# Slot and block numbers as contiguous rows, and a third edge pass that gathers one row per edge and makes exponential and product per step

## The chip, the cores and the metric

One core of a Trainium2 chip runs the whole program in one launch. The metric is the device time of an execution in microseconds; the profile is one execution recorded by the hardware profiler, and its span runs from the first to the last instruction.

## What is computed

Four graph layers over 12500 nodes of 96 features and 200000 edges, sorted by destination. Each layer normalises and rectifies x, gathers the row of each edge's source, sums per destination, multiplies by a small matrix and adds to x:

```python
h = relu(layernorm(x))
# 0: agg[n] = sum over edges of h[src] * weight;          x += [h, agg] @ W.T + b
# 1: agg[n] = sum of relu(h[src] + edge_attr @ We + be);  x += relu(batchnorm(relu((h + agg) @ W1 + b1) @ W2 + b2))
# 2: m = relu(h[src]) + 1e-7
#    a = exp(m - max) / sum(exp(m - max)) per destination and feature;  x += (h + sum(a * m)) @ W + b
# 3: attention: e = leaky(a_src[src] + a_dst[dst]), softmax per destination, sum of (h @ W)[src] * alpha; tanh
```

In layer 2 the maximum cancels, so the kernel sums exp(m) and m * exp(m) per destination and divides at the end.

## The kernel before

Nodes lie in 98 blocks of 128, edges in 1563 tiles of 128. A tile is worked on once for each block that it touches; one such piece is a step, and there are 1664 steps (208 times 8). In a step a 128x128 one-hot matrix `sel` (edge to node in the block, VectorE) is multiplied by the tile's rows (TensorE), and VectorE adds the product to the block's accumulator in SBUF.

Each layer has an edge pass. Before it the node values are written to a table in DRAM (`tab`, L382). GpSimd then gathers one tile after another by an indirect DMA into a ring of slots (`ering`, L445). The ring has 32 slots, in the third pass 16, as its rows are twice as wide: its table `A2` holds exp(m) and m * exp(m) side by side, made for all nodes ahead of the pass (ScalarE L735 and L737, VectorE L1027), so that its step sums 192 columns straight from the gathered rows.

SyncE (`follow_tiles`, L353) waits for gathered tiles, passes them on in fours and gives slots back to GpSimd when a tile's last step is done. ScalarE (`follow_steps`, L668) turns tiles into steps for the other engines.

Which block and which slot a step uses is read into engine registers, eight steps at a time. The numbers lie as pairs (block, slot) in `rec`, one row of SBUF. VectorE loads eight blocks with a stride of two (`load_blocks`, L929, passes one and three) or sixteen words in a row (`load_blocks_and_slots`, L933, passes two and four). TensorE loads eight slots with a stride of two (L502, passes one and four); for the narrow ring of the third pass there is a row of its own with slots modulo 16 (L500).

`pipelined` (L287) writes the order of each engine's queue: every stage has a lag in steps, and at each position the engine issues stage by stage. In the third pass VectorE runs one_hot at lag 0 and add at lag 2. In the attention pass (layer 3) it runs raw_logits (L1063), leaky (L1072), tile_max (L1077), old_max (L1084), new_max (L1090), shifted (L1095) and add_scaled (L1107, lag 12), TensorE turn_logits (L574), spread_max (L579) and sum_tile (L585, lag 10; its register load stands ahead of every eighth).

## Time and profile before

| | us |
|---|---|
| runs: median (lowest, highest) of 3 | 9320.62 (9312.39, 9324.18) |
| the profiled execution | 9318.11 |
| its span | 9316.3 |

| engine | busy us | share of the span |
|---|---|---|
| TensorE | 5954.9 | 64% |
| VectorE | 5883.8 | 63% |
| ScalarE | 2003.1 | 22% |
| GpSimd | 6082.7 | 65% |

The shares are means over stages with different limits, so the stages have to be read one by one. Register loads run on an engine's sequencer (written PEldq, DVEq, ACTq) and aren't counted as busy: the engine behind one shows idle time put down to "issue".

### The profile page before, as it was taken

The numbers are of one execution on the slowest core, as the hardware profiler recorded it, in microseconds if no ns is written. First come the engines' busy times: TensorE is split into PE (matmuls) and PEld (weight loads), VectorE is DVE, ScalarE is ACT, GpSimd is POOL, SyncE is SP. The second block draws the span as 40 slices with busy tenths as digits, with TensorE's granted clock in tenths as the row PEclk, the third lists the DMA queues.
The fourth block names the chain that finished last, engine by engine and source line by source line (L and its number), as shares of the span: only waits on it lengthen the run. The fifth ranks groups of instructions, "written<-read, shape, count | busy, mean of one in ns | idle before, by whom it ended". The sixth has DMA issues, their size and how long they took to land.

```text
span 9316.3 us, 180075 instructions
## 1 busy us (share of the span) xinstructions
PE 5954.9 (64%) x19234; PEld 4241.3 (46%) x19235; DVE 5883.8 (63%) x22501; ACT 2003.1 (22%) x6528; POOL 6082.7 (65%) x6313
## 2 busy tenths in 40 slices
PE   4777777777555655553455555555577676666765
PEld 2444444445444444443344444443455555555554
DVE  5555555556666666667544444446788888888888
ACT  0000000003222222223000000000344444444444
POOL 5777777772777777771677777775255555555553
PEclk6555555555555555556556666665555555555555
DMA  4334343432333333330322222221211111111111
GB/s 98 95 95 96 95 96 95 96 94 54 81 82 81 82 81 81 81 81 7 106 79 79 79 79 79 79 79 47 58 31 31 31 31 31 31 31 31 31 31 41
DMA packets 930242, 625.82 MB, mean 67 GB/s; under 512 B 733705, under 2 KB 829371, under 8 KB 930076
## 3 DMA queue, kind: packets, MB, share of 16 engines
q0 software_dynamic: 225904, 387.83, 17.7%
q10 hardware_dynamic: 519168, 191.00, 7.8%
q1 hardware_dynamic: 185132, 46.62, 2.3%
q14 instruction: 31, 0.25, 0.0%
q8 instruction: 7, 0.11, 0.0%
HBM read 513.13 MB, written 111.68 MB: 67 GB/s over the span
## 4 chain that ended last, share of the span: by engine, by line
POOL 41%; issue 29%; DVE 12%; PE 8%; DVEq 5%; DMA 3%; POOLq 1%; ACT 1%; SPq 0%; ACTq 0%
POOL gathered_rows L445 41%; DMA gathered_rows<-table,staged_index 3%; PE PS L585 2%; DVE new_max L1090 2%; PE PS L579 2%; DVEq L1063 2%; DVE old_max L1084 1%; PE PS L563 1%; DVE R L1107 1%; DVE work L1063 1%; DVE tile_max L1077 1%; DVEq L933 1%; DVEq L1084 1%; PE PS L514 1%; DVEq L1107 1%
## 5 line engine op out<-in xcount | busy, mean ns | idle before, releaser
L445 POOL DMA_INDIRECT gathered_rows<-table,staged_index x6252 | 5977.9, 956 | 2975.9 <-issue 1816.2
L563 PE MATMUL PS<-gathered_rows,work 128*128 x6656 | 2077.2, 473 | 1434.6 <-ACTq L673 630.5
L563 PEld LDWEIGHTS PS<-gathered_rows,work 128*128 128x128 f32 x6656 | 1615.8, 306 | 2250.0 <-issue 2232.0
L968 DVE TENSOR_TENSOR R<-R,PS 128x96 f32 (+1 forms) x4992 | 1431.9, 287 | 1199.1 <-PE PS L563 1066.6
L563 PE MATMUL PS<-work 128*128 128x96 f32 x3328 | 1169.4, 475 | 818.6 <-ACT work L707 803.3
L563 PEld LDWEIGHTS PS<-work 128*128 128x128 f32 x3328 | 833.3, 311 | 1154.8 <-ACT work L707 1095.1
L585 PE MATMUL PS<-gathered_rows,work 128*128 x3328 | 1033.2, 412 | 478.0 <-issue 444.3
L945 DVE TENSOR_SCALAR work<-iota,dst_in_block 128x128 f32<-128x128 f32 x3328 | 985.8, 296 | 420.7 <-issue 420.7
L585 PEld LDWEIGHTS PS<-gathered_rows,work 128*128 128x128 f32 x3328 | 854.7, 316 | 713.4 <-issue 713.4
L960 DVE TENSOR_TENSOR work<-gathered_rows,R 128x96 f32<-128x96 f32 x1664 | 433.0, 260 | 694.3 <-ACTq L673 687.1
L942 DVE TENSOR_SCALAR work<-iota,dst_in_block,weight_of_step 128x128 f32<-128x128 f32 x1664 | 612.9, 372 | 407.5 <-issue 407.5
L707 ACT ACTIVATE work<-work 128x96 f32<-128x96 f32 x1664 | 470.4, 283 | 1506.3 <-DVE work L960 1433.7
L755 ACT ACTIVATE rescale<-old_max,new_max 128x1 f32<-128x1 f32 x1664 | 488.3, 293 | 1133.5 <-DVE new_max L1090 1124.4
L579 PE MATMUL PS<-ident,new_max 128*128 128x128 f32 x1664 | 544.6, 429 | 267.0 <-DVE new_max L1090 255.6
L1107 DVE SCALAR_TENSOR_TENSOR R<-R,rescale,PS 128x97 f32 x1664 | 518.2, 311 | 285.8 <-PE PS L585 285.0
L746 ACT ACTIVATE off_block<-iota,dst_in_block 128x128 bf16<-128x128 f32 x1664 | 648.0, 390 | 184.0 <-issue 150.7
L551 PE MATMUL PS<-R 128*128 128x384 f32 x832 | 646.1, 880 | 1.2 <-DVE w4x L875 1.0
L1063 DVE SCALAR_TENSOR_TENSOR work<-off_block,gathered_rows,R 128x128 f32<-128x128 bf16 x1664 | 575.0, 346 | 29.6 <-ACT off_block L746 1.5
L574 PE MATMUL PS<-ident,work 128*128 128x128 f32 x1664 | 548.1, 431 | 54.7 <-DVE work L1072 32.4
L646 ACT COPY work<-R 128x96 f32 (+1 forms) x294 | 69.8, 266 | 2082.5 <-POOL R L435 2010.4
L1084 DVE SCALAR_TENSOR_TENSOR old_max<-new_max,weight_of_step,run_max 128x1 f32<-128x1 f32 x1664 | 360.6, 217 | 164.8 <-issue 164.4
L643 ACT COPY work<-R 128x96 f32 (+1 forms) x98 | 26.2, 267 | 2026.4 <-DVE R L968 1985.6
(158 smaller groups left out, 4514.4 us busy)
## 6 DMA issues: line engine op xcount, KB each, us to landing
gathered_rows<-table,staged_index POOLq DMA_INDIRECT x6252, 2.4
edge_products<-R ACTq DMA_DIRECT2D x416, 192.0 KB, 2.2
R<-edge_products ACTq DMA_DIRECT2D x1664, 48.0 KB
R<-in_eaT ACTq DMA_DIRECT2D x416, 64.0 KB
staged_index<-src_of_tile SPq DMA_DIRECT2D x784, 4.0 KB
table<-R SPq DMA_DIRECT2D x14, 672.0 KB, 4.3
table<-R SPq DMA_DIRECT2D x7, 1344.0 KB, 10.0
R<-ad_dram SPq DMA_DIRECT2D x1, 6272.0 KB, 19.3
```

What stands on the lines that cost most here:

```text
L445: pool.indirect_dma_start(ering[L][:, k, 0:W], None, tab[L], bass.IndirectOffsetOnAxis(ap=ib[:, k:k + 1], axis=0)).then_inc(gat[k], 16)
L551: pe.matmul(PS[:, 4 + q, 0:4 * D], eaq[:, q, :], wquad, start=True, stop=True).then_inc(ea_mm, 1)
L563: pe.matmul(PS[:, k % 4, 0:W], sel[:, k % 4, :], rhs, start=True, stop=True).then_inc(summed[L], 1)
L574: pe.transpose(half_bank(0, j), logit[:, j % 8, :], ident[:, :]).then_inc(psa, 1)
L579: pe.transpose(half_bank(2, j), ln_[:, j:j + 1].broadcast_to([P, P]), ident[:, :]).then_inc(psc, 1)
L585: pe.matmul(PS[:, 4 + k % 4, 0:D + 1], sel[:, k % 4, :], rows_of_slot(3, k, D + 1), start=True, stop=True)\
L746: act.activation(zb[:, k % 8, :], iota[:, :], ACT.Abs, bias=dstl[:, bass.DynSlice(g * RING + k, 1)], scale=BIG).then_inc(z_rdy, 1)
L942: dve.tensor_scalar(sel[:, k % 4, :], iota[:, :], dstl[:, bass.DynSlice(s, 1)], wst[:, bass.DynSlice(s, 1)], ALU.is_equal, ALU.mult).then_ ...
L945: dve.tensor_scalar(sel[:, k % 4, :], iota[:, :], dstl[:, bass.DynSlice(s, 1)], None, ALU.is_equal).then_inc(sel_rdy, 1)
L968: dve.tensor_tensor(ab, ab, PS[:, k % 4, 0:W], ALU.add).then_inc(added, 1)
L1063: dve.scalar_tensor_tensor(out=raw[:, k % 4, :], in0=zb[:, k % 8, :], scalar=ering[3][:, bass.DynSlice(slot, 1), D + 1:D + 2].rearrange("p ...
L1107: dve.scalar_tensor_tensor(out=ab, in0=ab, scalar=fac[:, k:k + 1], in1=PS[:, 4 + k % 4, 0:D + 1], op0=ALU.mult, op1=ALU.add).then_inc(adde ...
```

## The change

Blocks and slots get a contiguous row each, and the row of slots modulo 16 goes. VectorE's one load of sixteen words becomes two of eight. The third pass gathers the rectified row alone, with 32 slots. ScalarE makes the exponential of a step's tile and VectorE the product, into a ring of four (`ewk`), and TensorE sums from there; VectorE's add moves from lag 2 to lag 3. The passes over all nodes that made exponential and product go, and with them VectorE's wait for the written table ahead of the clearing of its accumulators. SyncE frees a slot on the product in place of the sum.

```diff
-SLOTS = (32, 32, 16, 32)
+SLOTS = (32, 32, 32, 32)
-        tab = [... for i, w in enumerate((D, D, 2 * D, D + 2))]
+        tab = [... for i, w in enumerate((D, D, D, D + 2))]
-        t1_row, slot16_row = (R[0:1, M0 + i * SW:M0 + (i + 1) * SW].bitcast(I32) for i in range(2))
+        t1_row = R[0:1, M0:M0 + SW].bitcast(I32)
+        ewk = work[:, 0:8 * D].rearrange("p (r f) -> p r f", r=4)
-        rec = rows_of[0:1, :].rearrange("p (s two) -> p s two", two=2)
+        block_of_step, slot32_of_step = rows_of[0:1, 0:SW], rows_of[0:1, SW:2 * SW]
-        slot16_of_step = rows_of[64:65, 0:SW]
@@ sync @@
-            for t, r in ((t1_of_step, t1_row), (slot16_of_step, slot16_row), (done_of_tile, last_row.bitcast(I32))):
+            for t, r in ((t1_of_step, t1_row), (done_of_tile, last_row.bitcast(I32))):
-            used = (summed[0], pre_rdy, summed[2], summed[3])
+            used = (summed[0], pre_rdy, em_rdy, summed[3])
-                vals = (H, H, A2, A3)[L]
+                vals = (H, H, H, A3)[L]
@@ tensor @@
                 s = g * RING + k
-                if L == 2:
-                    pe.load(slots[k:k + HALF], slot16_of_step[:, bass.DynSlice(s, HALF)])
-                else:
-                    pe.load(slots[k:k + HALF], rec[:, bass.DynSlice(s, HALF), 1:2].rearrange("p s a -> p (s a)"))
+                pe.load(slots[k:k + HALF], slot32_of_step[:, bass.DynSlice(s, HALF)])
                 def sum_tile(g, k):
-                    if k % HALF == 0 and L != 1:
+                    if k % HALF == 0 and L == 0:
                         load_slots(L, g, k)
+                    elif L == 2:
+                        pe.wait_ge(em_rdy, g * RING + (k + 1))
+                        rhs = ewk[:, k % 4, :]
@@ scalar @@
-                link(act.activation(H[:, cut(c), :], H[:, cut(c), :], ACT.Relu))
-
-                act.activation(A2[:, cut(c), 0:D], H[:, cut(c), :], ACT.Exp, bias=col[:, 3:4]).then_inc(h_new, 1)
-            pipelined(act, (0, follow_steps(2)))
+                act.activation(H[:, cut(c), :], H[:, cut(c), :], ACT.Relu).then_inc(tab_ready[2], 1)
+
+            def exponent(g, k):
+                if k % HALF == 0:
+                    act.load(sregs[k:k + HALF], slot32_of_step[:, bass.DynSlice(g * RING + k, HALF)])
+                slot = act.snap(sregs[k], min_val=0, max_val=SLOTS[2] - 1)
+                act.wait_ge(sel_rdy, g * RING + (2 * STEPS + k + 1))
+                act.activation(ewk[:, k % 4, 0:D], ering[2][:, bass.DynSlice(slot, 1), :].rearrange("p a f -> p (a f)"),
+                               ACT.Exp, bias=col[:, 3:4]).then_inc(exp_rdy, 1)
+
+            pipelined(act, (0, follow_steps(2)), (0, exponent))
@@ vector @@
-                dve.tensor_copy(rec[:, i * q:(i + 1) * q, 0:1].rearrange("p s a -> p (s a)"), b)
+                dve.tensor_copy(block_of_step[:, i * q:(i + 1) * q], b)
-            dve.tensor_scalar(rec[:, :, 1:2].rearrange("p s a -> p (s a)"), t_int, 31, None, ALU.bitwise_and)
-            dve.tensor_scalar(slot16_row, t_int, 15, None, ALU.bitwise_and)
+            dve.tensor_scalar(slot32_of_step, t_int, 31, None, ALU.bitwise_and)
             def load_blocks(g, k):
-                dve.load(regs[k:k + HALF], rec[:, bass.DynSlice(g * RING + k, HALF), 0:1].rearrange("p s a -> p (s a)"))
+                dve.load(regs[k:k + HALF], block_of_step[:, bass.DynSlice(g * RING + k, HALF)])
 
             def load_blocks_and_slots(g, k):
-                both = [r for j in range(k, k + HALF) for r in (regs[j], slots[j])]
-                dve.load(both, rec[:, bass.DynSlice(g * RING + k, HALF), :].rearrange("p s a -> p (s a)"))
+                load_blocks(g, k)
+                dve.load(slots[k:k + HALF], slot32_of_step[:, bass.DynSlice(g * RING + k, HALF)])
+                def product(g, k):
+                    slot = dve.snap(slots[k], min_val=0, max_val=SLOTS[2] - 1)
+                    dve.wait_ge(exp_rdy, g * RING + (k + 1))
+                    dve.scalar_tensor_tensor(out=ewk[:, k % 4, D:2 * D],
+                                             in0=ering[2][:, bass.DynSlice(slot, 1), :].rearrange("p a f -> p (a f)"),
+                                             scalar=SOFT_EPS, in1=ewk[:, k % 4, 0:D], op0=ALU.add, op1=ALU.mult).then_inc(em_rdy, 1)
-                    pipelined(dve, (0, one_hot), (2, add), load=load_blocks)
+                    pipelined(dve, (0, one_hot), (1, product), (3, add), load=load_blocks_and_slots)
-            def exp_times(c):
-                dve.wait_ge(h_new, c + 1)
-                dve.scalar_tensor_tensor(out=A2[:, cut(c), D:2 * D], in0=H[:, cut(c), :], scalar=SOFT_EPS, in1=A2[:, cut(c), 0:D],
-                                         op0=ALU.add, op1=ALU.mult).then_inc(tab_ready[2], 1)
-
-            lagged(CH, (0, lambda c: scale(2, c)), (2, exp_times))
-            dve.wait_ge(tab_wr[2], 16 * CH)
+            for c in range(CH):
+                scale(2, c)
             steps(2)
```

Waits on the number of placed rows and on `h_new` are lowered to match.

## Rows read from the trace of the kernel before

**Rows 1.** Windows: stretch, length us, then busy us (count) of PE, PEld, DVE, ACT, POOL.

```profile
122.00:2115.00 1993.00, 1512.12 (x4258) 980.04 (x4258) 1055.41 (x3779) 7.93 (x40) 1489.03 (x1563) 0.51 0.39 94
...
2248.00:4215.00 1967.00, 1164.29 (x3312) 829.28 (x3312) 1195.58 (x4968) 468.11 (x1656) 1487.63 (x1563) 0.50 0.36 81
...
4468.00:6435.00 1967.00, 1126.47 (x3328) 832.00 (x3328) 947.92 (x3330) 0.00 (x0) 1483.00 (x1556) 0.61 0.29 78
...
6712.00:9317.00 2605.00, 1782.06 (x6656) 1301.16 (x6656) 2108.93 (x9176) 1275.85 (x4168) 1503.55 (x1555) 0.53 0.16 33
...
6900.00:9200.00 2300.00, 1603.86 (x5994) 1171.63 (x5994) 1868.98 (x8245) 1140.44 (x3751) 1366.28 (x1412) 0.53 0.15 31
```

**Rows 2.** Line L445: gathers of second, third, last pass: ns min/median/max, first, last start.

```profile
L445 POOL DMA_INDIRECT gathered_rows<-table,staged_index x1551: 941/945/1032, 2259.2 to 4204.0; - x194
...
L445 POOL DMA_INDIRECT gathered_rows<-table,staged_index x1549: 942/947/1009, 4480.2 to 6419.0; - x194
...
L445 POOL DMA_INDIRECT gathered_rows<-table,staged_index x1412: 939/947/1130, 6900.2 to 9198.0; - x177
```

**Rows 3.** Waits, 6900 to 9200: us in total, times, longest us.

```profile
DVE R L1107 <- PE PS L585: 255.2, 187, 1.4
...
DVE old_max L1084 <- issue: 149.4, 188, 0.9
```

**Rows 4.** Timeline in the last pass: start us, us, engine line op [idle before <-releaser].

```profile
8006.20 0.69 PE L579 MATMUL PS<-ident,new_max 128*128 128x128 f32 x2 [1.06 <-DVE new_max L1090]
...
8008.46 0.14 DVE L1090 TENSOR_TENSOR new_max<-tile_max,old_max 128x1 f32<-128x1 f32 x1
...
8009.03 0.74 PE L585 MATMUL PS<-gathered_rows,work 128*128 x2 [2.14 <-issue]
...
8009.94 0.32 DVE L1107 SCALAR_TENSOR_TENSOR R<-R,rescale,PS 128x97 f32 x1 [1.33 <-PE PS L585]
```

**Rows 5.** Register loads by line, whole run: ns min/median/max, first, last start.

```profile
L502 PEldq TENSOR_LOAD <-rows_of_step x416: 1921/1927/2295, 120.6 to 9269.4; - x139
...
L500 PEldq TENSOR_LOAD <-rows_of_step x208: 587/591/794, 4348.5 to 6424.8; - x104
...
L933 DVEq TENSOR_LOAD <-rows_of_step x416: 1096/1101/1137, 2240.4 to 9255.5; - x139
...
L713 ACTq TENSOR_LOAD <-rows_of_step x208: 542/553/569, 2242.2 to 4197.3; - x104
...
L671 ACTq TENSOR_LOAD <-rows_of_step x1664: 272/285/1001, 114.2 to 9260.2; - x185
```

**Rows 6.** Timeline ahead of the third pass.

```profile
4419.19 4.49 DVE L847 TENSOR_TENSOR R<-R,ln_rstd 128x1344 f32<-128x1344 f32 x3
...
4458.81 0.96 POOL L445 DMA_INDIRECT gathered_rows<-table,staged_index  x1 [216.47 <-DMA table<-R]
...
4468.84 9.81 POOL L445 DMA_INDIRECT gathered_rows<-table,staged_index  x1 [0.30 <-issue]
...
4469.86 7.90 DVE L973 MEMSET R<- 128x9408 f32 x1 [1.91 <-issue]
```

**Rows 7.** Timeline ahead of the first pass.

```profile
99.89 10.37 DVE L847 TENSOR_TENSOR R<-R,ln_rstd 128x1344 f32<-128x1344 f32 x7
...
122.65 8.34 POOL L445 DMA_INDIRECT gathered_rows<-table,staged_index  x1 [45.04 <-DMA table<-R]
```

**Rows 8.** Groups by line: third pass, then second pass; xcount | busy us, mean ns.

```profile
L968 DVE TENSOR_TENSOR R<-R,PS 128x192 f32 x1442 | 510.4, 354 | 544.4 <-PE PS L563 485.9
...
L945 DVE TENSOR_SCALAR work<-iota,dst_in_block 128x128 f32<-128x128 f32 x1442 | 419.5, 291 | 342.5 <-issue 342.5
...
L960 DVE TENSOR_TENSOR work<-gathered_rows,R 128x96 f32<-128x96 f32 x1439 | 374.5, 260 | 596.5 <-ACTq L673 589.8 <-issue 4.0
...
L707 ACT ACTIVATE work<-work 128x96 f32<-128x96 f32 x1439 | 406.8, 283 | 1291.2 <-DVE work L960 1227.3 <-issue 64.0
```

**Rows 9.** Timeline of the set-up.

```profile
44.53 1.02 DVE L799 TENSOR_SCALAR R<-R 1x1664 int32<-1x1664 int32 x1
```

More of the change, by code:

```diff
@@ L71, in sem @@
             return ctx.enter_context(nc.semaphore(name))
-        tab = [nc.dram_tensor(f"table{i}", (NB * P, w), F32).ap() for i, w in enumerate((D, D, 2 * D, D + 2))]
+        tab = [nc.dram_tensor(f"table{i}", (NB * P, w), F32).ap() for i, w in enumerate((D, D, D, D + 2))]
         idx_dram = nc.dram_tensor("src_of_tile", (P, TR), I32).ap()
@@ L103, in build @@
         ering = [gathered[:, 0:n * w].rearrange("p (r f) -> p r f", f=w)
-                 for n, w in zip(SLOTS, (D, D, 2 * D, D + 2))]
+                 for n, w in zip(SLOTS, (D, D, D, D + 2))]
         work = sb("work", [P, 8 * D + 12 * P])
         raw, msg, pre, sel = (work[:, i * 4 * P:(i + 1) * 4 * P].rearrange("p (r e) -> p r e", r=4) for i in range(4))
+        ewk = work[:, 0:8 * D].rearrange("p (r f) -> p r f", r=4)
         logit = work[:, 4 * P:12 * P].rearrange("p (r e) -> p r e", r=8)
@@ L119, in build @@
         idx = wst[:, 0:TR].bitcast(I32)
-        rows_of = sb("rows_of_step", [65, 2 * SW], I32)
-        rec = rows_of[0:1, :].rearrange("p (s two) -> p s two", two=2)
+        rows_of = sb("rows_of_step", [33, 2 * SW], I32)
+        block_of_step, slot32_of_step = rows_of[0:1, 0:SW], rows_of[0:1, SW:2 * SW]
         t1_of_step = rows_of[32:33, 0:SW]
         done_of_tile = rows_of[32:33, SW:2 * SW]
-        slot16_of_step = rows_of[64:65, 0:SW]
         iota = sb("iota", [P, P])
@@ L207, in build @@
         prd = sem("weights_ready")
+        exp_rdy = sem("layer2_exp_ready")
+        em_rdy = sem("layer2_product_ready")
         d_st = sem("dense_staged")
@@ L337, in _ @@
             sp.wait_ge(s_rows, 1)
-            for t, r in ((t1_of_step, t1_row), (slot16_of_step, slot16_row), (done_of_tile, last_row.bitcast(I32))):
+            for t, r in ((t1_of_step, t1_row), (done_of_tile, last_row.bitcast(I32))):
                 sp.dma_start(t, r).then_inc(s_tab, 16)
-            sp.wait_ge(s_tab, 16 * 3)
+            sp.wait_ge(s_tab, 16 * 2)
             sp.wait_ge(wq_zero, 1)
@@ L423, in _ @@
             for L in range(4):
-                W = (D, D, 2 * D, D + 2)[L]
+                W = (D, D, D, D + 2)[L]
                 if L == 2:
@@ L493, in _ @@
             pe.wait_ge(s_dp, 5 + 2 * SCH)
-            pe.wait_ge(s_tab, 16 * 3)
+            pe.wait_ge(s_tab, 16 * 2)
             slots = [pe.alloc_register(f"slot{k}") for k in range(RING)]
@@ L690, in store_edge_products @@
                         .then_inc(ee_out[q], 16)
-            act.wait_ge(s_tab, 16 * 3)
+            act.wait_ge(s_tab, 16 * 2)
             for q in range(4):
@@ L734, in _ @@
                 act.wait_ge(ln_scl, 2 * CH + c + 1)
-                link(act.activation(H[:, cut(c), :], H[:, cut(c), :], ACT.Relu))
-                act.activation(A2[:, cut(c), 0:D], H[:, cut(c), :], ACT.Exp, bias=col[:, 3:4]).then_inc(h_new, 1)
-            pipelined(act, (0, follow_steps(2)))
+                act.activation(H[:, cut(c), :], H[:, cut(c), :], ACT.Relu).then_inc(tab_ready[2], 1)
+            sregs = [act.alloc_register(f"act_slot{k}") for k in range(RING)]
+            def exponent(g, k):
[6 more added lines that the diff above has]
+            pipelined(act, (0, follow_steps(2)), (0, exponent))
             dense(2)
-            act.wait_ge(h_new, 2 * CH)
+            act.wait_ge(h_new, CH)
             dense(3)
@@ L852, in norm_stats @@
                 dve.reciprocal(st2[:, :], st2[:, :]).then_inc(ln_inv, CH)
-            dve.wait_ge(s_tab, 16 * 3)
+            dve.wait_ge(s_tab, 16 * 2)
             dve.memset(wquad, 0.0).then_inc(wq_zero, 1)
@@ L1023, in _ @@
             norm_stats(2)
-            def exp_times(c):
-                dve.wait_ge(h_new, c + 1)
-                dve.scalar_tensor_tensor(out=A2[:, cut(c), D:2 * D], in0=H[:, cut(c), :], scalar=SOFT_EPS, in1=A2[:, cut(c), 0:D],
-                                         op0=ALU.add, op1=ALU.mult).then_inc(tab_ready[2], 1)
-            lagged(CH, (0, lambda c: scale(2, c)), (2, exp_times))
-            dve.wait_ge(tab_wr[2], 16 * CH)
+            for c in range(CH):
+                scale(2, c)
             steps(2)
             dense(2)
-            dve.wait_ge(h_new, 2 * CH)
+            dve.wait_ge(h_new, CH)
             dense(3)
```

## The prediction, worked out from these rows

> **What bounds the kernel now.** I read the busy time by stage first [rows 1]. The three edge passes (from 122, 2248 and 4468 us) take 1993, 1967 and 1967 us, although the third moves rows twice as wide. So width doesn't set their pace. The gathers of one pass come next [rows 2]: in the third, 1549 of them start between 4480.2 and 6419.0, a pitch of 1.2525 us (0.947 us of GpSimd and 0.30 us of issue between two), and the gap before one is "issue" [rows 6], not a wait for a free slot. In the second the pitch is (4204.0 - 2259.2) / 1550 = 1.2547 us. 1563 tiles at 1.25 us are 1957 us: in passes one to three GpSimd's descriptor work sets the time, and VectorE, ScalarE and TensorE have room (VectorE 948 of 1967 us in the third).
>
> The attention pass (6712 to 9317 us) is different. Its gathers wait for slots and take 2298 us for 1411, a pitch of 1.63 us. VectorE is busy 2109 of 2605 us and is the engine to follow. Its waits there [rows 3] are two, and both come once in 8 steps (1499 steps, 187 and 188 times): 1.36 us ahead of L1107 for TensorE's sum L585, and 0.8 us of "issue" ahead of L1084. One period shows both causes [rows 4]: TensorE ends its transpose L579 and starts L585 2.14 us later without waiting for any engine; VectorE has finished L1090 at 8008.60, and starts L1107 at 8009.94. What fills TensorE's 2.14 us is its sequencer's load of eight slot registers, L502, 1927 ns [rows 5], once in 8 steps. VectorE's 0.8 us is its own load of sixteen, L933, 1101 ns, less what was queued.
>
> **What a register load costs.** [rows 5] has all forms. Eight words with a stride of two: 1927 ns on TensorE. Eight neighbours: 591 ns on TensorE (L500, the narrow ring's row in the third pass), 553 ns on ScalarE. Sixteen neighbours on VectorE 1101 ns, one word on ScalarE 285 ns. Neighbours cost about 70 ns a word, strided words 240.
>
> **Part 1, attention pass, TensorE's load.** Eight strided become eight neighbours: 1927 - 591 = 1336 ns less, on the same engine and in L500's form. It stands wholly on the path: VectorE's wait behind it is 1.36 us, so 0.03 us of it should stay. All but the first of 208 loads: 207 x 1.336 = **-277 us**. What is late next is VectorE itself (9.97 us busy per 8 steps: 1869 us of rows 1 over 1499 / 8) and its own load. TensorE is busy 1604 us over the same 187 periods, 8.6 us each, plus 0.6 for the load, under the 11.0 us that the period would be; GpSimd needs 7.5 gathers x 1.27 = 9.5 us. Bounds: -282 (the whole 1.36 us) and, with the longest load seen on L500, 794 ns, 207 x 1.133 = -235.
>
> **Part 2, attention pass, VectorE's load.** Sixteen neighbours in one load become two loads of eight. No row has eight neighbours on VectorE. Half of 1101 ns is 550, ScalarE's eight 553, TensorE's 591; the second load brings its own address instruction, some 80 ns. I take 2 x 0.56 + 0.08 = 1.20 us against 1.10: 208 x 0.10 = **+21 us**, as this stall has no cover. Bounds 0 and 2 x 0.591 + 0.17 = 1.35: +52.
> The Trainium skill (DMA: Bandwidth & Descriptors, "Latency and other measured facts") states a floor of about 600 ns for a tensor_load. If that were the price of each, two would be 1.20 us too, the same +21. The trace disagrees with it as a floor: 285 ns for one word.
>
> **Part 3, third pass, ahead of the first gather.** Now ScalarE makes the exponential and VectorE the product over all nodes, and a table of double width is written: from the scaling at 4419.19 to the first gather at 4458.81 it is 39.6 us [rows 6]. Afterwards it is scale, rectify, write a table of single width, which is what the first pass does: from 99.89 to 122.65, 22.8 us [rows 7]. That is 16.9 us earlier. But VectorE no longer waits for the table before it clears its accumulators. The second clear, L973, held up one gather for 9.81 us (8.86 over the usual) [rows 6], as a clear did in the first pass (8.34 us) [rows 7]. I give each of the two clears those 9.8 us: begun after the last scale (4419.19 + 10.4 = 4429.6, the 10.4 from rows 7) they end near 4449.3. The first gather, started at 4442, then ends near 4450.2: 7.3 us lost in place of 8.9. Together **-18 us**; bounds -27 (not held up) and -9.
>
> **Part 4, third pass, the pace.** Each step gains an Exp 128x96 on ScalarE (283 ns by L707) and a two-input product on VectorE (260 ns by L960, 320 ns by L1107 with 97 columns) [rows 4, 8]. VectorE's step is then 291 + 354 + 0.3 us = 0.95 us summed. Its instructions overlap a little: today two of them sum to 0.645 and take 948 / 1664 = 0.57 [rows 1, 8], so three take about 0.57 + 0.27 = 0.84; with a load stall of 1.2 us per 8 steps 0.99 us. (The second pass, with three narrower ones, takes 1196 / 1664 = 0.72.) The pass allows 1967 / 1664 = 1.18. Exponential and product thus lie beside the gathers, and cost nothing on the path while a step stays under 1.18 us. The order of VectorE's queue is one_hot(i), product(i-1), add(i-3): behind a product that waits for exp(i-1) stand add(i-3) and one_hot(i+1), and behind those TensorE. The one-hot that releases exp is a whole turn ahead, and exp takes 0.28 us of a turn of 0.84, so that wait should be short outside the arrival of a new group of four. ScalarE's queue gets a load of 8 registers (0.55 us per 8 steps) and the Exp between two follow_steps: about 0.4 us per step, no bound. SyncE's release moves from summed to em_rdy, which is earlier, and the ring has 32 slots for 16; neither matters at a pitch set by issue. TensorE drops L500, off the path. What remains is the pitch of the gathers: beside two-input operations in the second pass it is 2.2 ns longer than in the third; 1562 x 2.2 ns = **+3 us**. Upper bound: the mean of the attention pass's gathers, 1366 / 1412 = 968 ns [rows 1], some 20 ns more: +31. Lower 0, as the narrow gather takes no less in the first two passes.
> **Tail of the third pass:** after the last arrival some 8 steps run at VectorE's pace, each 0.3 us longer: **+2.5 us** (0 to +8).
>
> **Part 5, the rest.** One operation of the set-up (L799, 1.0 us [rows 9]) and one small DMA fall away: **-1.5 us**. The other register loads (L502 and L929 in the first pass, L933 in the second) lie under the gathers: 0; without that cover the first pass would gain as the last one does.
>
> **Sum.** -277 + 21 - 18 + 3 + 2.5 - 1.5 = -270 us. The profiled execution took 9318.1 us (span 9316.3 and 1.8 around it), 2.5 under the median of the runs, 9320.6. 9318 - 270 = **9048 us**.
>
> **Rivals.**
> (a) The third pass becomes bound by the steps. Priced serially (one-hot 0.29, Exp 0.28, product 0.31, add 0.35, about 0.1 of hand-over, 0.15 of loads) a step is 1.48 us: 2463 us for 1966, +497, total 9545, **slower**. It begins to cost at 1.18 us a step, and turns the whole to slower at 1.34. For it: Exp stands between two operations of the same queue. Against it: the second pass has a ScalarE operation in the same place, with three VectorE operations, and keeps the gathers' pitch. 3% for slower, 5% for a step between 1.18 and 1.34 (midpoint 1.26, +133: 9181).
> (b) The gathers wait for the product. The product has two inputs in SBUF; if each gather stood still for one product (0.26 us), the pitch would be 1.51 and the pass 1563 x 0.26 = 406 us longer: 9454, **slower**. Against it: L960 has two such inputs too, once per step, and the gathers beside it show a median of 945 ns against 947 [rows 2]. 2%. The Trainium skill (SBUF — State Buffer, "Who interferes with whom") says that a VectorE instruction with two SBUF inputs contends with a GpSimd instruction that reads SBUF. By that rule this case would happen if the gather counted as a reader; the rows of the second pass speak against it.
> (c) A load of eight costs VectorE as much as one of sixteen. Then the stall grows by 1.1 us: 208 x 1.1 = 229 for 21, total 9256. Against it: 285, 553 and 591 ns for one and eight words. 4%.
> (d) Only half of TensorE's stall reaches VectorE, as another link (turned logits, the spread maximum, ScalarE's weights) stands close behind: 138 us less gain, 9186. In the period shown all of TensorE's later work shifts with it, so 4%. That the load of the new row is no faster than before, and the whole stays near 9320, gets 1%.
>
> **How the numbers follow.** The forecast has 81%. The range takes in the ends of the terms, which don't all fall the same way (all low 9007, all high 9163), and the near side of (a): **9010 to 9130**. Faster by over 0.2% (the finest that a measurement of this kernel tells from no change): 81 + 5 + 4 + 4 = 94%; same 1%; slower 5%.
>
> **What would show it.** Part 1: L502's place (the load of slots) at about 590 ns, and the wait of L1107 for L585 near nothing; the period of 8 steps 11.0 us for 12.3. Part 2: two loads on VectorE near 560 ns and a stall of 0.9 us ahead of L1084. Part 3: the first gather near 4440, held up to near 4450. Part 4: gathers of the third pass still at 1.25 us, VectorE at about 1400 us busy there. I am wrong if the gathers of the third pass show waits on SyncE of more than 0.3 us each, or if a new wait ahead of L1107, L1077 or L1095 appears in the attention pass.

## The result, and the profile after

| | us |
|---|---|
| runs before: median (lowest, highest) of 3 | 9320.62 (9312.39, 9324.18) |
| runs of the changed kernel: median (lowest, highest) of 3 | 9097.59 (9089.16, 9098.08) |
| ratio, 95% interval | 0.976, 0.9737 to 0.9782 |
| profiled execution of the changed kernel, its span | 9098.08, 9096.3 |

The change saves 223 us by the medians and 220 by the spans. The forecast was 270, the range 9010 to 9130: the time lies in it, 50 us above the forecast.

The windows of the changed kernel, one to a pass and the last to the end, with the columns of [rows 1]:

```profile
121.00:2113.00 1992.00, 1489.48 (x4239) 959.60 (x4240) 1043.67 (x3773) 6.23 (x31) 1489.99 (x1563) 0.53 0.39 94
2246.00:4213.00 1967.00, 1161.28 (x3304) 827.05 (x3304) 1202.39 (x4955) 467.24 (x1653) 1485.54 (x1560) 0.50 0.36 82
4440.00:6430.00 1990.00, 1345.07 (x3328) 783.92 (x3328) 1296.43 (x4995) 729.52 (x1767) 1494.29 (x1563) 0.59 0.18 40
6700.00:9096.00 2396.00, 1812.09 (x6656) 1309.22 (x6656) 2109.28 (x9176) 1276.06 (x4168) 1513.36 (x1561) 0.52 0.17 37
```

Against [rows 1]: the first three passes are as long as they were (the third window has ends chosen wider), though VectorE's busy time in the third went from 948 to 1296 us and what the DMA engines moved from 78 to 40 GB/s. The last window is 2396 us for 2605 with the same VectorE busy time, 2109 us: what went is idle time.

Waits of the changed kernel in the last pass, 6700 to 8980 us (us in total, times, longest), the counterpart of [rows 3]:

```profile
DVE old_max L1096 <- issue: 189.4, 201, 1.0
PE PS L587 <- issue: 161.1, 201, 0.9
...
DVE R L1119 <- issue: 30.4, 100, 0.3
```

VectorE's wait for TensorE's sum (255.2 us, 187 times) has all but gone (0.2 us, once). Its own load's stall ahead of old_max grew from 149.4 / 188 = 0.795 to 189.4 / 201 = 0.942 us. And there is a wait that [rows 3] doesn't have: 0.3 us of "issue" ahead of add_scaled, 100 times, once for two groups of eight. One turn of the loop holds sixteen steps, and add_scaled is its first instruction.

The register loads of the last pass, 6900 to 8600 us (ns min/median/max, first, last start), beside [rows 5]:

```profile
L501 PEldq TENSOR_LOAD <-rows_of_step x151: 587/592/600, 6906.6 to 8591.7; - x151
...
L939 DVEq TENSOR_LOAD <-rows_of_step x152: 594/600/617, 6903.4 to 8600.0; - x152
...
L943 DVEq FUSED_REGOPS  x151: 65/65/65, 6904.0 to 8589.2; - x151
L943 DVEq TENSOR_LOAD <-rows_of_step x151: 592/594/607, 6904.1 to 8589.3; - x151
```

TensorE's is as forecast (591). VectorE's two take 600 and 594 ns, not 560, with 65 ns between them for the second one's address. The spacing of TensorE's gives the period of eight steps: (8591.7 - 6906.6) / 150 = 11.23 us, where L502 of the kernel before gives (8595.9 - 6902.9) / 138 = 12.27.

The timeline of the changed kernel shows those waits over two groups of eight steps in a row: start us, us, engine line op, [idle before <-releaser]:

```profile
7701.79 0.58 PE L587 MATMUL PS<-gathered_rows,work 128*128 x2
7702.85 0.22 DVE L1096 SCALAR_TENSOR_TENSOR old_max<-new_max,weight_of_step,run_max 128x1 f32<-128x1 f32 x1 [0.97 <-issue]
...
7705.19 0.74 PE L587 MATMUL PS<-gathered_rows,work 128*128 x2 [0.80 <-issue]
...
7713.85 0.22 DVE L1096 SCALAR_TENSOR_TENSOR old_max<-new_max,weight_of_step,run_max 128x1 f32<-128x1 f32 x1 [0.93 <-issue]
...
7717.38 0.32 DVE L1119 SCALAR_TENSOR_TENSOR R<-R,rescale,PS 128x97 f32 x1 [0.31 <-issue]
```

TensorE's 0.80 us still comes once in eight steps, but no VectorE instruction waits for the sum behind it.

Ahead of the third pass (the counterpart of [rows 6]):

```profile
4425.43 10.37 DVE L857 TENSOR_TENSOR R<-R,ln_rstd 128x1344 f32<-128x1344 f32 x7
...
4437.71 7.90 DVE L989 MEMSET R<- 128x9408 f32 x1 [1.91 <-issue]
4447.23 9.10 POOL L447 DMA_INDIRECT gathered_rows<-table,staged_index  x1 [200.76 <-DMA table<-R]
4447.52 7.90 DVE L990 MEMSET R<- 128x9408 f32 x1 [1.91 <-issue]
```

From the scaling to the first gather it is 21.8 us for 39.6 (-17.8), and that gather is held up to 9.10 us where one of the kernel before was held to 9.81 (-0.7).

The third pass in steady state, 4600 to 6300 us, by groups (xcount | busy us, mean ns | idle before), beside [rows 8], and its gathers beside [rows 2]:

```profile
L447 POOL DMA_INDIRECT gathered_rows<-table,staged_index x1354 | 1287.2, 951 | 412.8 <-issue 407.9 <-SPq L371 4.9
...
L746 ACT ACTIVATE work<-gathered_rows,cols 128x96 f32 x1440 | 517.1, 372 | 824.5 <-DVE work L955 694.6 <-SPq L363 124.1 <-issue 1.0
L985 DVE TENSOR_TENSOR R<-R,PS 128x192 f32 x1440 | 509.6, 354 | 39.1
L955 DVE TENSOR_SCALAR work<-iota,dst_in_block 128x128 f32<-128x128 f32 x1440 | 445.3, 309 | 233.2 <-issue 233.2
L976 DVE SCALAR_TENSOR_TENSOR work<-gathered_rows,work 128x96 f32<-128x96 f32 x1440 | 373.6, 259 | 320.4 <-ACT work L746 310.1
```

```profile
L447 POOL DMA_INDIRECT gathered_rows<-table,staged_index x1354: 941/947/1043, 4600.0 to 6298.8; - x194
```

The pitch of the gathers is (6298.8 - 4600.0) / 1353 = 1.2556 us for 1.2525. They wait for SyncE 4.9 us in all, so the steps don't hold them.

Where the 220 us of the span went, from the same rows of both profiles:

| us | measured | forecast |
|---|---|---|
| last pass, first gather to the end of the span: 2614.2 to 2399.1 | -215.1 | -256 |
| head of the third pass (17.8 + 0.7) | -18.5 | -18 |
| third pass, pitch | +5.0 | +3 |
| its tail and the dense stage behind it | +2.4 | +2.5 |
| set-up, to the first gather | -1.7 | -1.5 |
| first gather of the first pass to the scaling ahead of the third | +8.0 | 0 |

They add up to -219.9.

### The profile page after: what moved, and what is told of

Read it like the earlier page. It is cut to its first block, busy times and chain, and to the rows that moved or that the text cites. A ratio compares the mean times of both kernels' runs of the same rounds, so it can differ in the third digit from the quotient of the medians.

```text
span 9096.3 us, 189355 instructions
## 1 busy us (share of the span) xinstructions
PE 6186.6 (68%) x19234; PEld 4186.8 (46%) x19235; DVE 6214.0 (68%) x24157; ACT 2722.3 (30%) x8287; POOL 6094.0 (67%) x6313
## 4 chain that ended last, share of the span: by engine, by line
POOL 47%; issue 24%; DVE 12%; PE 8%; DVEq 6%; DMA 1%; POOLq 1%; ACT 0%; ACTq 0%; SPq 0%
POOL gathered_rows L447 47%; PE PS L587 2%; DVE new_max L1102 2%; PE PS L581 2%; DVEq L943 2%; DVE old_max L1096 2%; DVEq L1075 1%; DVE work L1075 1%; DVE work L1107 1%; DVE R L1119 1%; DVE tile_max L1089 1%; PE PS L513 1%; DVEq L939 1%; DVEq L1096 1%; DVEq L1119 1%
## 5 line engine op out<-in xcount | busy, mean ns | idle before, releaser
L565 PE MATMUL PS<-work 128*128 128x96 f32 (+1 forms) x6656 | 2514.5, 518 | 1547.4 <-ACT work L709 812.0
L565 PEld LDWEIGHTS PS<-work 128*128 128x128 f32 x6656 | 1617.1, 302 | 2444.5 <-DVE work L976 1278.9
L565 PE MATMUL PS<-gathered_rows,work 128*128 x3328 | 937.7, 435 | 501.1 <-ACTq L675 298.5
L565 PEld LDWEIGHTS PS<-gathered_rows,work 128*128 128x128 f32 x3328 | 766.5, 315 | 1019.9 <-issue 1016.5
L955 DVE TENSOR_SCALAR work<-iota,dst_in_block 128x128 f32<-128x128 f32 x3328 | 1013.6, 305 | 316.2 <-issue 295.4
L587 PE MATMUL PS<-gathered_rows,work 128*128 x3328 | 1068.6, 423 | 191.9 <-issue 166.5
L587 PEld LDWEIGHTS PS<-gathered_rows,work 128*128 128x128 f32 x3328 | 855.7, 317 | 463.9 <-issue 453.7
L746 ACT ACTIVATE work<-gathered_rows,cols 128x96 f32 x1664 | 597.4, 372 | 956.2 <-DVE work L955 805.1
L976 DVE SCALAR_TENSOR_TENSOR work<-gathered_rows,work 128x96 f32<-128x96 f32 x1664 | 431.6, 259 | 377.7 <-ACT work L746 365.5
L645 ACT COPY work<-R 128x96 f32 (+1 forms) x98 | 26.2, 267 | 2031.2 <-DVE R L985 1986.7
L1075 DVE SCALAR_TENSOR_TENSOR work<-off_block,gathered_rows,R 128x128 f32<-128x128 bf16 x1664 | 578.3, 348 | 35.9 <-ACT off_block L757 2.0
L1119 DVE SCALAR_TENSOR_TENSOR R<-R,rescale,PS 128x97 f32 x1664 | 517.4, 311 | 33.1 <-issue 31.0
```

The lines of the kernel that those rows point to most:

```text
L565: pe.matmul(PS[:, k % 4, 0:W], sel[:, k % 4, :], rhs, start=True, stop=True).then_inc(summed[L], 1)
L587: pe.matmul(PS[:, 4 + k % 4, 0:D + 1], sel[:, k % 4, :], rows_of_slot(3, k, D + 1), start=True, stop=True)\
L746: act.activation(ewk[:, k % 4, 0:D], ering[2][:, bass.DynSlice(slot, 1), :].rearrange("p a f -> p (a f)"), ACT.Exp, bias=col[:, 3:4]).then ...
L955: dve.tensor_scalar(sel[:, k % 4, :], iota[:, :], dstl[:, bass.DynSlice(s, 1)], None, ALU.is_equal).then_inc(sel_rdy, 1)
L1075: dve.scalar_tensor_tensor(out=raw[:, k % 4, :], in0=zb[:, k % 8, :], scalar=ering[3][:, bass.DynSlice(slot, 1), D + 1:D + 2].rearrange("p ...
L1119: dve.scalar_tensor_tensor(out=ab, in0=ab, scalar=fac[:, k:k + 1], in1=PS[:, 4 + k % 4, 0:D + 1], op0=ALU.mult, op1=ALU.add).then_inc(adde ...
```

## The experiments

Each kernel is compared with the changed one or with the one before. "Period" is that of eight steps of the last pass, from the spacing of TensorE's slot loads between 6900 and 8600 us; there are 208 of them. The diffs are excerpts: lines that lay out the rows in the set-up, or that only follow from the lines shown, are left out.

**Rows alone.** The kernel before with only the rows made contiguous; the third pass keeps its double-width gathers.

```diff
-        rec = rows_of[0:1, :].rearrange("p (s two) -> p s two", two=2)
+        block_of_step, slot32_of_step = rows_of[0:1, 0:SW], rows_of[0:1, SW:2 * SW]
-                    pe.load(slots[k:k + HALF], rec[:, bass.DynSlice(s, HALF), 1:2].rearrange("p s a -> p (s a)"))
+                    pe.load(slots[k:k + HALF], slot32_of_step[:, bass.DynSlice(s, HALF)])
-                dve.load(both, rec[:, bass.DynSlice(g * RING + k, HALF), :].rearrange("p s a -> p (s a)"))
+                load_blocks(g, k)
+                dve.load(slots[k:k + HALF], slot32_of_step[:, bass.DynSlice(g * RING + k, HALF)])
```

> The kernel before with the contiguous rows alone (the third pass as it was, 16 slots, its own slot row). If the register loads make the gain (my theory), the last pass falls by some 215 us as in the changed kernel (2614 to about 2400 us from its first gather to the end) and the total is 9090 to 9115. The rival, that the narrow gathers and the smaller table make it (less traffic on the DMA engines), expects 9300 to 9320 here.

Measured: 9121.5 (9109.6 to 9126.8), ratio 0.9798 (0.9782 to 0.9815), 191 us under the kernel before of its session; the median lies 6 us above what was expected. Period 11.35. The stall of VectorE's two loads, 6900 to 8600 us:

```profile
DVE old_max L1084 <- issue: 150.6, 150, 1.1
```

That is 1.00 us in eight steps, for 0.94 in the changed kernel, whose last pass has the same text.

**The step's change alone.** The changed kernel with the numbers in pairs again: TensorE's load strided, VectorE's one load of sixteen.

```diff
-        block_of_step, slot32_of_step = rows_of[0:1, 0:SW], rows_of[0:1, SW:2 * SW]
+        rec = rows_of[0:1, :].rearrange("p (s two) -> p s two", two=2)
-                pe.load(slots[k:k + HALF], slot32_of_step[:, bass.DynSlice(s, HALF)])
+                pe.load(slots[k:k + HALF], rec[:, bass.DynSlice(s, HALF), 1:2].rearrange("p s a -> p (s a)"))
```

> The changed kernel with the numbers in pairs again: only the third pass is new, ScalarE loads its slots with a stride of two. My theory: the last pass is as before (period of 8 steps 12.27 us), the third pass starts 17 us earlier and loses most of it to the clear and a slightly longer pitch of the gathers; total 9300 to 9315. The rival (DMA traffic) expects 9090 to 9150.

Measured: 9283.92 (9272.8 to 9288.0), ratio 0.997 (0.9959 to 0.9982). Its waits in the last pass, 6900 to 8600 us, are close to those of the kernel before, which has 189.6 and 110.5 us there:

```profile
DVE R L1119 <- PE PS L587: 192.0, 139, 1.4
DVE old_max L1096 <- issue: 101.0, 139, 0.8
```

The gain is the rows' (191 us alone) with a small one of the step's change (28 us alone). The 0.3 us ahead of L1119 isn't there: with TensorE's stall in place, the sum is later than the loop's own wait. The time lies 16 us under the 9300 that was the least expected. Most of that is in the last pass, whose text is the one of the kernel before: 2601.8 us from the first gather to the end of the span for 2614.2, period 12.21 for 12.27.

**One load for VectorE, TensorE's row contiguous.** The pairs stay for VectorE; TensorE and ScalarE read a row of slots of their own. From the kernel above to this one nothing but their slot row changes (and the operation and the small DMA of the set-up that fill it), from this one to the changed kernel only VectorE's load.

```diff
+        rec = rows_of[0:1, :].rearrange("p (s two) -> p s two", two=2)
+        slot32_of_step = rows_of[64:65, 0:SW]
-                load_blocks(g, k)
-                dve.load(slots[k:k + HALF], slot32_of_step[:, bass.DynSlice(g * RING + k, HALF)])
+                both = [r for j in range(k, k + HALF) for r in (regs[j], slots[j])]
+                dve.load(both, rec[:, bass.DynSlice(g * RING + k, HALF), :].rearrange("p s a -> p (s a)"))
```

> The changed kernel, but VectorE reads its pairs with one load of 16 words again, while TensorE and ScalarE read a contiguous slot row of their own. If two loads of 595 ns in place of one of 1101 are what VectorE's longer stall is made of (0.94 us for 0.81), the stall goes back to 0.81 us and the total falls by 208 x 0.136 = 28 us, to about 9070. If the longer stall comes from something else in the new queue, the total stays at 9098. The 0.3 us ahead of the scaled add, once in 16 steps, should stay in both cases.

Measured: 9042.98 (9042.0 to 9048.9), ratio 0.9714 (0.9697 to 0.973). TensorE's contiguous row is worth 9283.9 - 9043.0 = 241 us, and splitting VectorE's load costs 9085.1 (the changed kernel again, below) - 9043.0 = 42 us, twice the 21 of the forecast and more than the 28 expected here. The two were measured in different sessions, in which the kernel before took 9311.2 and 9312.2 us. The periods agree: 11.01 here for 11.23, and 208 x 0.22 = 46 us. The stall of its one load, 6900 to 8600 us, is 0.72 us in eight steps for 0.94:

```profile
DVE old_max L1098 <- issue: 111.4, 155, 0.8
```

**Four loads of four.** Blocks and slots are loaded by fours, at alternate pairs of steps, so that no load has another behind it and no registers are copied.

```diff
-                if k % HALF == 0:
-                    if not (isinstance(g, int) and g == 0):
-                        for j in range(2):
-                            dve.reg_mov(late[j], regs[k + HALF - 2 + j])
-                    load_blocks_and_slots(g, k)
+                if isinstance(g, int) and g == 0 and k == 0:
+                    dve.load(slots[0:4], slot32_of_step[:, 0:4])
+                if k % 4 == 0:
+                    dve.load(regs[k:k + 4], block_of_step[:, bass.DynSlice(g * RING + k, 4)])
+                if k % 4 == 2 and not (isinstance(g, int) and g == ITERS - 1 and k == RING - 2):
+                    n = (k + 2) % RING
+                    dve.load(slots[n:n + 4], slot32_of_step[:, bass.DynSlice(g * RING + (k + 2), 4)])
```

> The changed kernel; in the last pass VectorE loads four words at a time, blocks and slots two steps apart, so four loads of some 285 to 310 ns spread over 8 steps in place of two of 595 in a row. If a load only stalls VectorE by what exceeds the 0.3 us of work already queued, nearly all of the 0.94 us per 8 steps goes: period about 10.4 us for 11.23, total 8920 to 8950. If each load costs a stall of its own whatever its length (the rival), the stalls add up to as much as before or more, and the total is 9090 or above.

Measured: 9026.59 (9020.3 to 9030.8), ratio 0.9694 (0.9678 to 0.971). Period 10.96. A load of four on VectorE, twice in eight steps from each row:

```profile
L1066 DVEq TENSOR_LOAD <-rows_of_step x311: 340/344/361, 6901.2 to 8599.3; - x156
```

Faster than the changed kernel, but by 58 to 71 us, not by the 150 or more expected. The expectation took short loads to vanish behind queued work. They don't.

**No loads on VectorE.** This leaves VectorE's register loads out of the last pass, and with them the copies of two registers and the slot's address in L1075.

```diff
-                if k % HALF == 0:
-                    ...
-                    load_blocks_and_slots(g, k)
+                pass
-                                         scalar=ering[3][:, bass.DynSlice(slot, 1), D + 1:D + 2].rearrange("p a f -> p (a f)"),
+                                         scalar=col[:, 3:4],
```

> The changed kernel, but VectorE loads no register in the last pass: it adds to whatever blocks its registers hold, and the raw logits take a constant in place of the source's term (both left out of the computation; instructions and shapes are the same otherwise). This is the floor for what VectorE's loads cost. My theory: the stall of 0.95 us and the 0.16 us behind it go, the 0.3 us once in 16 steps ahead of the scaled add stays, the period falls from 11.24 to about 10.15 us and the total to some 8870. If the period stays above 10.6 us, something else (TensorE, ScalarE, or the gathers at 9.5 us) bounds the pass right behind the loads.

Measured: 8811.0 (8806.9 to 8814.7), ratio 0.9465 (0.9449 to 0.9481). Period 9.95, total 59 us under what was expected. VectorE is busy 1669.9 of the 1700 us from 6900 to 8600, so nothing but its own work bounds the pass. Its waits there:

```profile
DVE R L1111 <- issue: 25.8, 79, 0.3
DVE R L1111 <- PE PS L587: 2.0, 6, 0.3
```

So the loads and what hangs on them cost the changed kernel 11.23 - 9.95 = 1.28 us in eight steps, for 1.19 us of loads. The lists of idle time show 1.10 of it (142.3 us ahead of old_max and 24.4 ahead of the raw logits, over 151 groups of eight); the rest is VectorE's busy time, 9.98 us in eight steps with the loads and 9.77 without. The wait of 0.3 us at the head of the loop stays with no load near it, so it isn't a load's.

**Loads of four, behind leaky.** The same loads as above at another place of the queue.

```diff
-            pipelined(dve, (12, add_scaled), (8, shifted, "pair"), (1, next_blocks), (6, old_max), ...
-                      (3, leaky, "pair"), (6, new_max))
+            pipelined(dve, (12, add_scaled), (8, shifted, "pair"), (6, old_max), ...
+                      (3, leaky, "pair"), (0, next_blocks), (6, new_max))
```

> As the kernel with loads of four, but each load stands behind leaky and ahead of new_max, where VectorE has its three longest instructions (tile_max, raw_logits, leaky) queued, and not behind shifted. If what a load costs is its length less the work that is queued at its place, these four loads of 345 ns cost nearly nothing: period about 10.3 us for 10.96, total 8900. If the place does not matter (a load costs a fixed share wherever it stands), the total stays at 9027.

Measured: 9028.65 (9023.5 to 9036.6), ratio 0.9698 (0.9682 to 0.9715). Period 10.98. The place changes nothing: in neither of the two places tried is a load free.

**The product twice and three times.** In the third pass the product is also written to one or two spare places.

```diff
+                    for e in range(1):   # three times: range(2)
+                        dve.scalar_tensor_tensor(out=work[:, 8 * D + (4 * e + k % 4) * D:8 * D + (4 * e + k % 4 + 1) * D],
+                                                 in0=ering[2][:, bass.DynSlice(slot, 1), :].rearrange("p a f -> p (a f)"),
+                                                 scalar=SOFT_EPS, in1=ewk[:, k % 4, 0:D], op0=ALU.add, op1=ALU.mult)
```

> The changed kernel with one more product per step in the third pass, into unused space (its result is not used). VectorE's step goes from 0.78 us busy plus 0.12 us of load stall to some 1.1 us, still under the 1.18 us that the gathers allow: my theory expects the third pass within 5 us of before (1970 us from first to last gather) and the gathers' mean still at 950 to 960 ns. The rival, that a two-input operation holds up the gathers by its own length, expects a longer pitch in proportion (another 0.2 us per gather).

> Two more products per step in the third pass (results not used). VectorE's step would be about 1.3 us, over 1.18: now the pass is bound by the steps, gathers wait on SyncE, and the pass takes about 1664 x 1.32 = 2200 us for 1970. If the pass stays at 1970 us the point at which it turns lies higher than I worked out.

Measured, one run each: 9158.31 and 9208.78. Groups of the third pass, 4600 to 6300 us, with the product twice:

```profile
L447 POOL DMA_INDIRECT gathered_rows<-table,staged_index x1325 | 1297.4, 979 | 403.8 <-issue 393.1 <-SPq L371 10.7
```

and three times, with the gathers by length (ns min/median/max) beneath:

```profile
L447 POOL DMA_INDIRECT gathered_rows<-table,staged_index x1282 | 1309.9, 1022 | 390.7 <-issue 381.6 <-SPq L371 9.1
```

```profile
L447 POOL DMA_INDIRECT gathered_rows<-table,staged_index x1282: 940/945/1559, 4599.9 to 6299.3; - x184
```

Neither theory's numbers came. The gathers don't wait for SyncE more than before (10.7 and 9.1 us for 4.9), so the steps don't set the pace even with three products. VectorE is busy 1359.5 us over 1362 steps there, 1.00 us a step and not the 1.3 expected, so the point of 1.18 us at which rival (a) was to begin was not reached, and where the pass turns stays untested. Instead some gathers grow longer: the mean is 951, 979 and 1022 ns with one, two and three products, the longest 1043, 1305 and 1559, while the median stays at 945 to 947. The pitch goes to 1.284 and 1.327 us. With one product rival (b) doesn't happen; with two or three in a row it happens in part. Other VectorE work of the same length was not put in their place, so it is not shown that the second input is the cause.
The Trainium skill (SBUF — State Buffer, "Who interferes with whom") says that a VectorE instruction with two SBUF inputs contends with a GpSimd instruction that reads SBUF. If a gather counts as one that reads, the longer gathers beside two and three such products (979 and 1022 ns) agree with it; beside one there is next to nothing (951 against 948 ns in the same stretch of the kernel before).

**The changed kernel again**, with no edit, in the session of the next two.

> The changed kernel itself, beside the next two on the same chip. Ratio to the kernel before as measured first, 0.974 to 0.978; the period of the last pass 11.2 to 11.35 us.

Measured: 9085.09 (9083.4 to 9085.5), ratio 0.9756 (0.9743 to 0.9769). Period 11.23, as in the first profile; 12.5 us less in all, mostly outside the last pass.

**Three things together.** Loads of four, the second clear with the first one's value, and a VectorE loop of 32 steps in place of 16, to halve the waits at its head.

```diff
-                    dve.memset(acc[:, :, D:2 * D], 0.0).then_inc(added, 1)
+                    dve.memset(acc[:, :, D:2 * D], NO_EDGE).then_inc(added, 1)
+            if twice:
+                with eng.Fori(0, (ITERS - 1) // 2) as h:
+                    for j in range(2 * RING):
+                        issue(h * 2, top + j, STEPS)
```

> The kernel with loads of four, with two more edits: the second clear ahead of the third pass writes 1e-30 in place of 0.0 (the sums change by nothing that matters), and VectorE's loop of the last pass holds 32 steps in place of 16. If the wait of 0.3 us ahead of the scaled add is the way back to the head of the loop, it comes once in 32 steps: about 52 x 0.3 = 16 us less. If a clear holds up the gathers only when it writes zero, as the first clear of the kernel before (1e-30) did not, the first gather of the third pass takes 0.95 us for 9.1 and the pass is 8 us earlier. Total about 24 us under 9027: 9000. If the wait comes from instruction fetch of any 16 steps, it stays; if clears hold up gathers whatever they write, the first gather still takes some 9 us.

Measured: 9226.07 (9221.3 to 9228.0), ratio 0.9906 (0.9891 to 0.9922), some 200 us slower than loads of four alone. Waits of the last pass, 6900 to 8600 us:

```profile
DVE R L1125 <- issue: 141.0, 36, 4.5
```

and the instruction queues of the page (packets, MB, share), of this kernel and of the changed one:

```profile
q14 instruction: 339, 2.78, 0.1%
```

```profile
q14 instruction: 35, 0.29, 0.0%
```

The doubled loop fetches its instructions anew: 304 more packets, and a wait of 3.9 us on average (141.0 / 36, the longest 4.5) at the head of each turn, in place of two of 0.3. That is 200 us over 52 turns. What the 0.3 us at the head of the shorter loop is stays open. The first gather of the third pass was held to 9.09 us again, so the value of the clear isn't what holds it.
The Trainium skill (Runtime: NRT & Kernel Launch, "Instruction fetch mechanics") says that an engine keeps two blocks of instructions, and that a taken branch out of them waits for a fetch. The wait and the packets here agree with that; how many blocks are kept no trace shows.

**Two loads of eight, four steps apart.**

```diff
-                    load_blocks_and_slots(g, k)
+                    load_blocks(g, k)
+                if k % HALF == 4 and not (isinstance(g, int) and g == ITERS - 1 and k == RING - 4):
+                    n = (k + 4) % RING
+                    dve.load(slots[n:n + HALF], slot32_of_step[:, bass.DynSlice(g * RING + (k + 4), HALF)])
```

> The changed kernel, but in the last pass VectorE's two loads of eight stand four steps apart and not back to back. If a load costs VectorE its length less a little work that is queued at its place (0.1 us each, from the kernel with loads of four: 1.02 us paid for 1.38), two apart cost 1190 - 200 = 1.0 us for the 1.29 that they cost back to back: period about 10.95 us, total 60 us under the changed kernel on this chip. If being back to back is not what made them dear, the total stays.

Measured: 9046.79 (9044.4 to 9050.3), ratio 0.9716 (0.9703 to 0.9729): 38 us under the changed kernel of its session, for 60 expected. Period 11.04. The stall is two short ones now:

```profile
DVE old_max L1101 <- issue: 64.1, 289, 0.3
```

**Loads of four, and the clears in the other order.** This is to tell whether the half that is cleared holds up the gather.

```diff
-                    dve.memset(acc[:, :, 0:D], NO_EDGE)
-                    dve.memset(acc[:, :, D:2 * D], 0.0).then_inc(added, 1)
+                    dve.memset(acc[:, :, D:2 * D], 0.0)
+                    dve.memset(acc[:, :, 0:D], NO_EDGE).then_inc(added, 1)
```

> The kernel with loads of four and the two clears ahead of the third pass in the other order: the right half of the accumulators (0.0) first, the left half (1e-30) second. The second clear runs while the first gather is issued. If what let the gathers pass in the kernel before was the left half, the first gather takes 0.95 us for 9.1 and the total is some 8 us under 9027. If a clear that is already running when a gather starts always holds it up, the first gather takes about 9 us again, and the total stays at 9027.

Measured: 9021.03 (9014.3 to 9026.4), ratio 0.9688 (0.9672 to 0.9704). It is the fastest that computes everything, level with loads of four alone. The timeline ahead of its third pass:

```profile
4425.31 7.90 DVE L989 MEMSET R<- 128x9408 f32 x1 [1.91 <-issue]
4434.83 9.09 POOL L447 DMA_INDIRECT gathered_rows<-table,staged_index  x1 [198.52 <-DMA table<-R]
4435.12 7.90 DVE L990 MEMSET R<- 128x9408 f32 x1 [1.91 <-issue]
```

Whichever half and value the second clear has, the gather that starts with it is held to 9.1 us, and it ends 0.9 us after the clear does (4443.9 and 4443.0 us here, 4456.3 and 4455.4 in the changed kernel, 4478.7 and 4477.8 in the kernel before). The same holds for the gathers that the clears ahead of the first and second passes of the kernel before held, to 8.34 us (131.0 and 130.1) and to 3.95 (2252.6 and 2251.7). Why the first clear of the kernel before let the gathers beside it pass stays open.

## Why the prediction was right, and where it was not

**Part 1, TensorE's load: the mechanism was right, the size off.** Only TensorE's and ScalarE's slot row differs between the two kernels of 9283.9 and 9043.0 us, and it is worth 241 us of the total and 248.6 us of the last pass (table below). From the kernel before to the changed one, by the waits, VectorE's idle time ahead of add_scaled went from 255.2 / 187 = 1.365 us in eight steps to 30.4 / 201 = 0.151: 208 x 1.214 = -252 us for -277. "So 0.03 us of it should stay" failed: 0.15 stayed, the wait of 0.3 us at the head of each turn of the loop. TensorE's stall had covered it, and the trace before couldn't show it, as a wait is put down to what came last. The prediction's list of what is late next had VectorE's work and its load, not its loop.

**Part 2, VectorE's loads: the term was mis-sized.** The last pass, from its first gather to the end of the span, in the four kernels that lead from the one before to the changed one:

| | last pass, us | difference | forecast |
|---|---|---|---|
| kernel before | 2614.2 | | |
| the step's change alone | 2601.8 | -12.4 | 0 |
| with TensorE's row contiguous | 2353.2 | -248.6 | -277 |
| changed kernel (VectorE's load split) | 2399.1 | +45.9 | +21 |

By the stalls ahead of old_max splitting the load costs 0.94 - 0.72 = 0.22 us in eight steps, and from the kernel before to rows alone 1.00 - 0.795 = 0.21: the term was 42 to 46 us for 21. Between the kernel before and the changed one the stall grew by less, 0.147 us, because the step's change made it 0.06 to 0.07 us shorter with either form of load.

Two things went wrong. Each load takes 594 to 600 ns, above the row that I took as nearest (ScalarE's 553); TensorE's 591 would have been right. With the 65 ns of the second one's address the two are 1.26 us long for the 1.20 assumed, which makes 208 x 0.16 = +33 us. And little of a load is hidden, where the prediction took the old stall for the length "less what was queued": over the kernel without loads two back to back (1.19 us in all) cost 1.28, two apart 1.09, one of sixteen (1.10) 1.06, four of four (1.38) 1.01. Only of the four short ones is more than a tenth hidden, about a quarter. The price over the kernel without loads holds the register copies and L1075's address as well, so the loads' own part is somewhat less than these numbers.

**A gain that the sum didn't have.** The step's change shortened the last pass, whose text it leaves alone, by 12.4 us with the numbers in pairs and by 24.2 with the rows contiguous (2423.3 us with rows alone, 2399.1 in the changed kernel). No run shows why. Without it the time would lie 62 to 74 us above the forecast and not 50, still in the range: that much of its nearness is luck.

**Part 3, head of the third pass: right** in both terms, 17.8 us earlier for 16.9, and a gather held up to 9.1 us for 8.2. The end of the hold-up came 6 us later than forecast only because all of it began 6.2 us later (scaling at 4425.43 for 4419.19).

**Part 4: right where it matters.** The pass is still paced by its gathers, at 1.2556 us for 1.2525; +5.0 for +3. Of its rows two were off with no effect: VectorE is busy 1296 us, not 1400, and the Exp takes 372 ns, not the 283 of the Relu. Rival (a)'s turning point of 1.18 us a step was not put to the test: even three products make VectorE's step 1.00 us of work. The tail's +2.5 (measured +2.4) and Part 5's -1.5 (-1.7) were right.

**What the sum didn't have: +8.0 us** up to the scaling ahead of the third pass. Some of it is +1.1 and +1.0 in the two passes; +3.7 is the dense stage between them (160.9 to 164.6 us) and +2.2 the one ahead of the scaling (206.7 to 208.9). No instruction there was changed. TensorE's granted clock there differs between executions. The windows 2092 to 2120 us show 0.62 after, where the kernel before had 0.74, and over 2098 to 2226 the kernel with rows alone had 0.73, where the kernel before had 0.55 and the changed one 0.53:

```profile
2092.00:2120.00 28.00, 23.17 (x120) 20.65 (x120) 16.98 (x49) 9.71 (x45) 0.00 (x0) 0.62 0.06 15
```

```profile
2098.00:2226.00 128.00, 100.50 (x584) 90.16 (x584) 97.26 (x241) 53.83 (x203) 0.00 (x0) 0.73 0.12 33
```

The same stage took 148.9 us there. So such a term goes either way. The changed kernel itself, measured again, had 0.74 over the first of these windows, took 160.6 us for the stage and ended 12.5 us earlier. What sets the clock of one execution stays open.

**The rivals.** (a) fell: no wait on SyncE. (b) fell for one product: 951 against 948 ns. (c) fell: 597 ns for eight words, 1102 for sixteen, and the stall grew by 0.22 us, not by 1.1. (d) fell: from the step's change alone to the kernel with TensorE's row contiguous VectorE's wait ahead of add_scaled lost 208 x 1.21 = 251 us, and the last pass 248.6.

## What to carry to other kernels

Lay numbers that an engine loads into registers as a contiguous row for each reader: eight words took 592 ns instead of 1926. On the engine that bounds a stage count a register load at nearly its full length, spread single loads apart instead of issuing two back to back (38 us here), and before booking the whole of a stall as gain ask what else it has been covering, the loop's own wait above all. Narrower gathers give nothing where GpSimd's own time per gather (0.95 us and 0.30 of issue here) paces them, and a longer loop body must be tried, not assumed: this one cost some 200 us in waits at its head, with 339 instruction packets for 35.

## What was not expected of the hardware

- A contiguous load on VectorE took 344 ns for four words, 597 for eight, 1102 for sixteen: about 63 ns a word and 90 once. With a stride of two, eight words took 1926 ns on TensorE, about 240 a word.
- A turn of VectorE's loop of 16 steps begins with a wait of 0.3 us; of 32 steps, with one of 3.9 us on average and up to 4.5.
- A clear of 128x9408 fp32, shown as 7.9 us after 1.9 us of issue, held up a gather started beside it until 0.9 us after the clear, for 3.95 to 9.81 us in all. Only the first clear ahead of the third pass of the kernel before did not.
- ScalarE loads its table once per turn of the third pass's loop: 90 times 1283 ns in 1700 us, beside the gathers and at no cost here:

```profile
L746 ACT ACT_TABLE_LOAD x90 | 115.5, 1283 | 244.4 <-DVE work L955 199.5 <-SPq L363 44.9
```
